# Last layer's weights applied to the normalised rows in the attention pass, not behind the third hop

## The chip, the cores and the metric

One core of one Trainium2 chip runs the whole program; the seven other cores are idle. The metric is the device time of one execution in microseconds (us). Engines: TensorE (PE for its matmuls, PEld for its weight loads), VectorE (DVE), ScalarE (ACT), GpSimd (POOL), SyncE (SP, which here only issues transfers). A transfer can be issued by SP, ACT or POOL. PSUM has eight banks, written by TensorE and read by VectorE and ScalarE.

## The reference, cut to what matters

A graph of 12,500 nodes with 64 features and 212,500 directed edges (every edge both ways, and one loop for each node) goes through four layers; behind each stands a residual add and a layer norm over the features. The last two are what the change touches:

```python
# third layer: h = feat @ weight + h_bias; messages weighed by edge_weight1, summed by destination
x = _layernorm(x + _L2_gnn_ref(x, edge_weight1, src, dst, L2_gnn_weight, L2_gnn_h_bias), axis=-1)

# last layer: three hops over the normalised adjacency with loops added, then a 64 x 64 product
deg  = segment_sum(ones, dst)                    # loops counted
norm = rsqrt(deg)[src] * rsqrt(deg)[dst]
h = x
for _ in range(3):
    h = segment_sum(norm[:, None] * h[src], dst)
x = _layernorm(x + (h @ W + b), axis=-1)
```

The hops mix rows and `W` mixes features, so `W` can be applied in front of the first hop or behind the third.

## The kernel before

**Tiling.** The 12,500 rows are padded to 98 tiles of 128 (`NT`), grouped in 14 blocks of 7 tiles (`NB`, `TB`; 896 rows). Edges lie in 128 groups of 13 x 128 (`GROUPS`, `C`). An early phase builds a dense matrix of edge counts, 98 x 98 tiles of 128 x 128 in fp8, in DRAM (`counts`). A hop is a product of that matrix and the scaled rows. Rows are kept as two fp16 halves (high and low) side by side, so one 128 x 128 matmul carries both. The 1/sqrt(degree) factors are applied as row scalings between hops.

**Attention pass** (third layer). POOL gathers rows by indirect DMA, 13 issues for a group (`gather`, L356; the issue is L366), into one of two slots. VectorE makes weighed one-hot tiles (`place`, L1011; L1018), TensorE multiplies (`att_group`, L962; L967) and VectorE adds the 64 x 128 window to the sums (L1027). POOL may refill a slot once the group that lay there is summed. Destinations are sorted, so blocks of rows become final while the pass still runs: block b when group 12 + 9b - 1 has been added (`BEFORE`, `EACH`). The last of the 14 blocks (`EARLY` = 13) is final only at the end of the pass. For each block an order written out by hand, guarded by one counter `l_turn` (`l2_steps`, L909), runs 15 steps across the engines, in step 0 of its nine groups (`step`, L975 on TensorE and L1043 on VectorE): sums to `sta` (ACT L562), transposed back to rows (PE L536), residual added (DVE L600), layer norm (L566, L569, ACT L573, L576, ACT L579, L582, L586), row kept as residual (ACT L591), row times 1/sqrt(degree) times 4096 (`scaled`, L2031), high half (L923), low half (L926), both kept (ACT L930).

**First hop.** In steps 1 to 7 of a block's groups TensorE multiplies the block's rows with the matching columns of `counts`, two parts in each step (`part_product`, L944; L957), which ACT loads two parts ahead (`part_load`, L915; L919) and VectorE adds up (`part_added`, L1039 and L1041). Step 8 has nothing. For block 13 all this comes behind the pass, with nothing beside it.

**Second hop** (`times_counts`, L868). 98 output tiles, each 98 matmuls (`product`, L857; L863) with one more for the loop (L873). SP loads each tile of `counts` in two halves as TensorE frees them (`counts_in`, L838; L845).

**Third hop** (`turns` with `d_out`, L1631 on TensorE, L1418 on ACT, L2054 on VectorE). The same 98 x 98 matmuls by blocks of 7 tiles (in 3, 2 and 2), with a chain of 16 steps for each block, placed in a period by the table `LAST_AT` (L325): product (steps 1 to 3, PE L863, loop L1533), high and low added (4, DVE L1803), row scaling (5, `last_scaled`, L2035), transposed (6, `node_by_feat`, PE L544), copied to `sta` (7, `take_feat`, ACT L550 and L551), times `W` (8, `times_w`, PE L556), residual added (9, DVE L600), layer norm (10 to 15), result (16, L586), stored by SP (`store_out`, L1192; L1194). Blocks alternate between two sets of banks; the PE steps of one block stand between the tiles of the next.

The edge pass of the second layer, in front of all this, begins with `edges_to_sums_pe` (L1551) and `edges_to_sums_dve` (L1812), where the change adds small steps.

Of the kernel before, what the change touches and what calls it, by code (L numbers as in the profile page):

```python
# [5 lines left out]
P = 128  # L6
N = 12500
E = 212500
H = 64
# [8 lines left out]
TB = 7  # L18
NB = NT // TB
# [40 lines left out]
def gnn_program(nc, x_rows, x_feat, src_idx, dst_idx, src_flat, dst_flat, att, edge_feat, consts, valid, weights,  # L60
# [6 lines left out]
    with ctx:  # L67
# [123 lines left out]
        eps = sb("eps", [P, 1])  # L191

# [92 lines left out]
        l_turn = sem("l2_turn")  # L285

# [23 lines left out]
        def done(ins, d, h):  # L310
# [14 lines left out]
        LAST_AT = {1: 1, 2: 21, 3: 41, 4: 51, 5: 52, 6: 71, 7: 80, 8: 91, 9: 95, 10: 96, 11: 97, 12: 98, 13: 99, 14: 100,  # L325
                   15: 101, 16: 102}
# [581 lines left out]
        L2_STEPS = 15  # L908
# [23 lines left out]
        def early_act(act, b, k, groups):  # L932
# [3 lines left out]
            l2_steps(act, b, [(1, sums_to_sta), *ln_act(4), (11, keep_resid), (15, keep_block(k))])  # L936
# [7 lines left out]
        def part_product(pe, b, k, j, last_block=False):  # L944
# [4 lines left out]
            hold(pe, l_turn, L2_STEPS * b + (16 if last_block else 15))  # L949
# [19 lines left out]

        def early_pe(pe):  # L970
# [3 lines left out]

            def step(b, k, st):  # L975
                if st == 0:
                    l2_steps(pe, b, [(2, feat_by_node)])
                elif st <= NB // 2:
                    for j in (2 * st - 2, 2 * st - 1):
                        part_product(pe, b, k, j)  # L980
# [23 lines left out]
        def early_dve(dve, l2_work):  # L1004
            V.memset(feat[0:H, :], 0.0).then_inc(s_pre, 1)
# [37 lines left out]
            def step(b, k, st):  # L1043
                if st == 0:
                    l2_steps(dve, b, [*l2_work, (13, high_of_block(k)), (14, low_of_block(k))])
                elif st <= NB // 2:
                    for j in (2 * st - 2, 2 * st - 1):
                        part_added(b, j)
# [95 lines left out]
        def _(sp):  # L1144
# [22 lines left out]
            with sp.If(ok > 0):  # L1167
# [24 lines left out]
                def store_out(i, h):  # L1192
                    hold(sp, d_out.turn[h], i * d_out.steps + 1)
# [87 lines left out]
        def _(act):  # L1281
# [127 lines left out]
            with act.If(ok > 0):  # L1409
# [8 lines left out]
                turns(act, d_out, [(7, take_feat), *ln_act(10)], LAST_AT.get, DENSE_PERIOD)  # L1418
# [18 lines left out]
        def _(pe):  # L1437
# [113 lines left out]
            def edges_to_sums_pe(early=False):  # L1551
# [9 lines left out]
                if early:  # L1561
                    pe.wait_ge(s_norm, 4)
                    T.matmul(bank[7][:, 0:H], diag[H:P, :], wts[H:P, W_L2, :], start=True, stop=True).then_inc(s_norm, 1)
                pe.wait_ge(s_eacc[0], 1)
# [55 lines left out]
            with pe.If(ok > 0):  # L1620
# [9 lines left out]
                open_turns(pe, d_out)  # L1630
                turns(pe, d_out, [(1, dense(2, parts[0], 0, 3)), (2, dense(2, parts[0], 3, 5)),  # L1631
                                  (3, dense(2, parts[0], 5, TB)), (6, node_by_feat(1)), (8, times_w(W_L3))],
# [23 lines left out]
        def _(dve):  # L1656
# [155 lines left out]
            def edges_to_sums_dve(n_win, before, early=False):  # L1812
# [3 lines left out]
                if early:  # L1816
# [10 lines left out]
                    for lo in (0, H):  # L1827
                        V.tensor_scalar(diag[H:P, lo:lo + H], ident[H:P, H:P], 1.0 / H, None, ALU.subtract).then_inc(s_norm, 1)
                        V.tensor_copy(w_norm[lo:lo + H, 0, :], ident[lo:lo + H, lo:lo + H]).then_inc(s_norm, 1)
                    dve.wait_ge(s_norm, 5)  # L1830
                    V.tensor_copy(w_norm[:, 1, :], bank[7][:, 0:H]).then_inc(s_norm, 1)
                with dve.Fori(0, ITERS) as i:
# [171 lines left out]
                if early:  # L2004
                    early_dve(dve, [(3, add_resid), *ln_dve(4), (10, ln_scale(1)), (11, scaled)])
# [24 lines left out]
            def scaled(b, h):  # L2030
                return V.scalar_tensor_tensor(nod[:, h, 0, :, :], nod[:, h, 1, :, :], PART_SCALE, by_tile(dinv, b),  # L2031
                                              ALU.mult, ALU.mult)

            def last_scaled(b, h):
                return V.scalar_tensor_tensor(nod[:, h, 1, :, :], nod[:, h, 1, :, :], 1.0 / (PART_SCALE * COUNT_UNIT),  # L2035
                                              by_tile(dinv, b), ALU.mult, ALU.mult)
# [7 lines left out]
            with dve.If(ok > 0):  # L2044
# [9 lines left out]
                turns(dve, d_out, [(4, both_parts(2)), (5, last_scaled), (9, lambda b, h: add_resid(b, h, 3)),  # L2054
                                   *ln_dve(10), (16, result_d)], LAST_AT.get, DENSE_PERIOD)
# [98 lines left out]
```

## Time and profile before

| | us |
|---|---|
| three runs: lowest, median, highest | 7751.47, 7751.79, 7754.62 |
| the profiled execution: its own time | 7756.2 |
| its span (first to last instruction) | 7754.3 |
| attention pass, gathers issued | 4409.2 to 6493.6 |
| first hop behind the pass | 6507 to 6590 |
| second hop | 6597 to 7141 |
| third hop's products | 7146 to 7737 |

The profile gives for each engine what it did and what ended its idle time; the chain of waits follows the program back from its last instruction, and names what released each step. TensorE's granted clock is given as a share of its full 2.4 GHz: 1.00 or 0.50 (1.2 GHz), with values between for a stretch that has both. "x14" behind a line is a count of merged instructions; an fp32 matmul shows as two. The program's time is 1.9 us above the span.

### The profile page before, as it was taken

How to read it: one execution, taken by the hardware profiler on the slowest of the kernel's cores; microseconds unless marked ns; L12 is line 12 of the kernel's file. 1: busy time of each engine (PE TensorE's matmuls, PEld its weight loads, DVE VectorE, ACT ScalarE, POOL GpSimd, SP SyncE). 2: the span in 40 equal slices, each digit the busy share in tenths (PEclk: the TensorE clock that was granted, in tenths of full speed). 3: DMA queues.
4: the chain of work that ended last, by engine and by line, in shares of the span. 5: the costliest groups of instructions: out<-in, count | busy, mean ns of one | idle time of the engine just before them, and what ended most of it. 6: DMA issues, size and time to landing. Idle time of an engine off the chain costs nothing.

```text
span 7754.3 us, 162987 instructions
## 1 busy us (share of the span) xinstructions
PE 5193.7 (67%) x62971; PEld 4676.6 (60%) x62971; DVE 2918.5 (38%) x5181; ACT 1301.6 (17%) x1613; POOL 3566.4 (46%) x3543
## 2 busy tenths in 40 slices
PE   5999989994444444444466336656656656999999
PEld 5999959993222222222255236655555656999999
DVE  6999931112111111111178434444444444111111
ACT  3777730000000000000066300000000000000000
POOL 2111100005777777777765177777777773000000
PEclk9999989996666666666699567777777778999999
DMA  4444408883333333333376113434434434898887
GB/s 118 186 180 184 185 34 263 275 277 101 94 94 95 95 95 95 95 95 95 92 232 194 36 34 104 110 94 110 111 94 111 111 94 139 274 293 281 275 273 242
DMA packets 559744, 1154.73 MB, mean 149 GB/s; under 512 B 155246, under 2 KB 367216, under 8 KB 546464
## 3 DMA queue, kind: packets, MB, share of 16 engines
q1 hardware_dynamic: 234784, 794.54, 32.1%
q10 hardware_dynamic: 215616, 239.17, 9.4%
q0 software_dynamic: 108896, 114.33, 7.3%
q8 instruction: 369, 6.05, 0.3%
q14 instruction: 79, 0.65, 0.0%
HBM read 898.83 MB, written 248.88 MB: 148 GB/s over the span
## 4 chain that ended last, share of the span: by engine, by line
POOL 36%; PE 26%; issue 16%; DVE 2%; ACT 2%; DMA 2%; DVEq 1%; POOLq 0%; ACTq 0%; SPq 0%; PEldq 0%
POOL gath L366 36%; PE banks L863 21%; PE banks L967 2%; DMA gath<-tab_l,idx 1%; DVE area L1898 1%; ACT gath L1387 1%; ACT banks L1384 1%; PE banks L544 1%; PE banks L556 1%; PE banks L1547 1%; PE banks L957 1%; DVEq L1910 0%; DMA gath<-counts 0%; ACT feat L1349 0%; PE banks L1542 0%
## 5 line engine op out<-in xcount | busy, mean ns | idle before, releaser
L366 POOL DMA_INDIRECT gath<-tab_l,idx x3328 | 3149.1, 946 | 2109.7 <-DMA idx<-src_idx 1096.3
L1556 PE MATMUL banks<-area,ones 128*128 128x448 f32 (+1 forms) x1040 | 674.0, 821 | 1205.1 <-DVE area L1840 1205.0
L967 PE MATMUL banks<-oneh,gath 128*64 128x128 f32 x3328 | 697.9, 404 | 891.9 <-DMA gath<-tab_l,idx 891.9
L1556 PEld LDWEIGHTS banks<-area,ones 128*128 128x128 f32 x1040 | 308.6, 312 | 1528.4 <-issue 1527.5
L967 PEld LDWEIGHTS banks<-oneh,gath 128*64 128x64 f32 x3328 | 658.5, 219 | 917.5 <-DMA gath<-tab_l,idx 917.5
L1840 DVE TENSOR_TENSOR area<-gath,banks 128x448 f32<-128x448 f32 (+1 forms) x256 | 138.9, 584 | 1660.1 <-DMA gath<-tab_l,idx 1653.6
L829 ACT CAST wide<-banks 128x784 uint16<-128x784 f32 x784 | 651.4, 858 | 221.9 <-PE banks L786 221.6
L798 PE MATMUL banks<-feat,wide 128*128 128x129 f16 x9604 | 670.7, 220 | 0.3 <-ACT wide L829 0.3
L798 PEld LDWEIGHTS banks<-feat,wide 128*128 128x128 fp8e4 x9604 | 606.3, 97 | 0.6 <-issue 0.5
L863 PE MATMUL banks<-wide,gath 128*128 128x128 f16 x9604 | 557.4, 220 | 20.4 <-DMA gath<-counts 20.4
L863 PEld LDWEIGHTS banks<-wide,gath 128*128 128x128 fp8e4 x9604 | 544.8, 98 | 22.2 <-issue 21.8
L1018 DVE TENSOR_SCALAR oneh<-banks,group_w 128x128 f32<-128x128 f32 x1664 | 542.0, 401 | 36.4 <-DVE group_w L1014 36.4
L863 PE MATMUL banks<-wide,oneh 128*128 128x128 f16 x9604 | 552.3, 219 | 0.0
L863 PEld LDWEIGHTS banks<-wide,oneh 128*128 128x128 fp8e4 x9604 | 539.9, 98 | 1.4 <-issue 1.0
L1363 ACT ACTIVATE area<-area 128x832 f32<-128x832 f32 x128 | 114.7, 896 | 1994.0 <-DVE group_w L1846 1947.0
L1027 DVE TENSOR_TENSOR feat<-feat,banks 64x128 f32 x128 | 35.8, 280 | 1083.8 <-PE banks L967 1082.0
L674 POOL DMA_INDIRECT area<-src_flat,cell_i x25 | 94.4, 3776 | 669.8 <-DVE caught L734 658.7
L753 DVE TENSOR_TENSOR area<-kept 128x6272 f16<-128x6272 f16 x98 | 334.9, 3417 | 29.0 <-ACT kept L817 29.0
L562 ACT COPY area<-feat 64x896 f32 (+1 forms) x14 | 13.1, 938 | 1762.0 <-DVE feat L1027 1649.7
L1597 PE MATMUL banks<-oneh,gath 128*64 128x128 fp8e4 x3328 | 223.3, 222 | 116.7 <-DVE gath L1905 72.2
L957 PE MATMUL banks<-area,gath 128*128 128x128 f16 x4802 | 293.0, 221 | 0.0
L1230 POOL TENSOR_TENSOR area<-area,bn 128x832 f32<-128x832 f32 x128 | 248.1, 1943 | 95.3 <-DMA area<-edge_h 86.6
(257 smaller groups left out, 6542.4 us busy)
## 6 DMA issues: line engine op xcount, KB each, us to landing
gath<-counts SPq DMA_DIRECT2D x294, 784.0 KB, 4.5
oneh<-counts SPq DMA_DIRECT2D x294, 784.0 KB, 4.5
counts<-wide SPq DMA_DIRECT2D x98, 1568.0 KB, 5.2
gath<-counts ACTq DMA_DIRECT2D x98, 784.0 KB, 4.7
area<-counts ACTq DMA_DIRECT2D x98, 784.0 KB, 4.8
area<-edge_feat SPq DMA_DIRECT2D x128, 448.0 KB, 4.3
gath<-tab_l,idx POOLq DMA_INDIRECT x3328, 2.4
edge_h<-area ACTq DMA_DIRECT2D x128, 416.0 KB, 5.1
```

Of the source, the lines that this page charges most:

```text
L366: pool.indirect_dma_start(out=to[:, h, c, 0:H], out_offset=None, in_=table[:, :], in_offset=bass.IndirectOffsetOnAxis(ap=idx[:, slot, c:c ...
L753: V.tensor_tensor(pair_oh[u], field(1, PAIR), numbers(PAIR), ALU.is_equal)
L798: last = T.matmul(bank[4 + u][:, 0:2 * H + 1], slab[u].bitcast(f8)[:, s * P:(s + 1) * P], rows1[:, s, 0:2 * H + 1], start=(s == 0), stop=( ...
L829: S.copy(to.rearrange("p s (b d) -> p b s d", d=2), banks[:, 2 * (g % 2):2 * (g % 2) + 2, :].rearrange("p b (h n) -> p (b h) n", h=2) [:, ...
L863: last = T.matmul(to, tile_in[u].bitcast(f8)[:, s * P:(s + 1) * P], of[:, s, :, :].rearrange("p a f -> p (a f)"), start=(s == 0 and end), ...
L957: last = T.matmul(to, part_in[u].bitcast(f8)[:, t, s * P:(s + 1) * P], block_rows[:, k % 2, s, :, :].rearrange("p a f -> p (a f)"), start= ...
L967: last = T.matmul(window[h][0:H, :], near[:, h, c, :], oneh[:, h, c, :], start=(c == 0), stop=(c == C - 1))
L1018: ins = V.tensor_scalar(oneh[:, h, c, :], iota_p, group_w[:, h, 0, c:c + 1], group_w[:, h, 1, c:c + 1], ALU.is_equal, ALU.mult)
L1230: pool.tensor_tensor(scaled_in[s], values_in[s], bn[:, 1:2, :].to_broadcast([P, C, H]), ALU.mult)\
L1556: ins = T.matmul(bank[n][:, 0:(hi - lo) * H], ones[:, :], src[:, lo:hi, :].rearrange("p c f -> p (c f)"), start=first and lo == 0, stop=la ...
L1597: last = T.matmul(window[h][0:H, :], part[h][:, c, :], onehots_of(msg_oh[s])[:, c, :], start=(part is msg_hi and c == 0), stop=(part is ms ...
L1840: last = V.tensor_tensor(ebuf[:, h, lo:hi, :], gath[:, h, lo:hi, 0:H], edge_p[h][:, 0:hi - lo, half, :], ALU.add)
```

## The change

`W` is applied to the normalised rows of each block in the attention pass, before the first hop, as two steps more on TensorE (transposition, product) and one on ACT, in step 1 of the block's groups; VectorE's scaling of the row then reads the product in PSUM. The parts of the first hop move from steps 1 to 7 to steps 2 to 8 (for block 12, which has only eight groups: three parts in steps 2 and 3, then two). Behind the third hop the transposition, the copy, the product with `W` and their places in the period are gone, and the residual is added from SBUF. Since `W` can enlarge the rows, a scale for the fp16 halves is found from `W` at the start of the edge pass (`w3`). The diff, cut to its core:

```diff
+        w3 = sb("w3", [P, 6])
...
-        LAST_AT = {1: 1, 2: 21, 3: 41, 4: 51, 5: 52, 6: 71, 7: 80, 8: 91, 9: 95, 10: 96, 11: 97, 12: 98, 13: 99, 14: 100,
-                   15: 101, 16: 102}
+        LAST_AT = {1: 1, 2: 21, 3: 41, 4: 51, 5: 52, 6: 53, 7: 54, 8: 55, 9: 56, 10: 57, 11: 58, 12: 59, 13: 60}
+        d_last = Turns("d_last", 13, of=d_out)
...
-        L2_STEPS = 15
+        L2_STEPS = 18
...
-            l2_steps(act, b, [(1, sums_to_sta), *ln_act(4), (11, keep_resid), (15, keep_block(k))])
+            l2_steps(act, b, [(1, sums_to_sta), *ln_act(4), (11, keep_resid), (13, take_feat), (18, keep_block(k))])
...
+        def parts_at(k, st):
+            if k == EARLY or st < 2:
+                return range(0)
+            if k < EARLY - 1:
+                return range(2 * (st - 2), 2 * (st - 1))
+            return range(3 * (st - 2), 3 * (st - 1)) if st < 4 else range(2 * st - 2, 2 * st)
...
+            def rows_by_feat(b, h):
+                hold(pe, c_ev, 2 * NB * b + 3)
+                return node_by_feat(1)(b, h)
+
+            def last_weights(b, h):
+                for t in range(TB):
+                    last = T.matmul(nb(h, 0)[:, t * H:(t + 1) * H], sta[H:P, h, t * P:(t + 1) * P], wts[H:P, W_L3, :],
+                                    start=True, stop=True)
+                return last
+
             def step(b, k, st):
                 if st == 0:
                     l2_steps(pe, b, [(2, feat_by_node)])
-                elif st <= NB // 2:
-                    for j in (2 * st - 2, 2 * st - 1):
-                        part_product(pe, b, k, j)
+                if st == 1 or k == EARLY:
+                    l2_steps(pe, b, [(11, rows_by_feat), (14, last_weights)])
+                for j in parts_at(k, st):
+                    part_product(pe, b, k, j)
...
+            def weighed_rows(b, h):
+                return V.scalar_tensor_tensor(nod[:, h, 0, :, :], nodes(h, 0), w3[:, 4:5], by_tile(dinv, b), ALU.mult, ALU.mult)
...
                 if st == 0:
-                    l2_steps(dve, b, [*l2_work, (13, high_of_block(k)), (14, low_of_block(k))])
-                elif st <= NB // 2:
-                    for j in (2 * st - 2, 2 * st - 1):
-                        part_added(b, j)
+                    l2_steps(dve, b, l2_work)
+                if st == 1 or k == EARLY:
+                    l2_steps(dve, b, [(15, weighed_rows), (16, high_of_block(k)), (17, low_of_block(k))])
+                for j in parts_at(k, st):
+                    part_added(b, j)
...
-                turns(act, d_out, [(7, take_feat), *ln_act(10)], LAST_AT.get, DENSE_PERIOD)
+                turns(act, d_last, ln_act(7), LAST_AT.get, DENSE_PERIOD)
...
                     T.matmul(bank[7][:, 0:H], diag[H:P, :], wts[H:P, W_L2, :], start=True, stop=True).then_inc(s_norm, 1)
+                    pe.wait_ge(s_norm, 6)
+                    pe.wait_ge(s_w3, 1)
+                    T.matmul(bank[7][0:1, H:2 * H], w3[H:P, 0:1], ident[H:P, H:P], start=True, stop=True).then_inc(s_w3, 1)
+                    pe.wait_ge(s_w3, 5)
+                    T.matmul(bank[7][:, P:P + 2], ones[0:1, :], w3[0:1, 2:4], start=True, stop=True).then_inc(s_w3, 1)
...
-                                  (3, dense(2, parts[0], 5, TB)), (6, node_by_feat(1)), (8, times_w(W_L3))],
+                                  (3, dense(2, parts[0], 5, TB))],
                       LAST_AT.get, DENSE_PERIOD, written_out=True)
...
+                    V.tensor_reduce(w3[H:P, 0:1], wts[H:P, W_L3, :], AX.X, ALU.max, apply_absolute_value=True)\
+                        .then_inc(s_w3, 1)
...
+                    dve.wait_ge(s_w3, 2)
+                    V.tensor_reduce(w3[0:1, 1:2], bank[7][0:1, H:2 * H], AX.X, ALU.max).then_inc(s_w3, 1)
+                    dve.wait_ge(s_w3, 3)
+                    V.tensor_scalar(w3[0:1, 3:4], w3[0:1, 1:2], 1e-30, 8.0 / PART_SCALE, ALU.max, ALU.mult).then_inc(s_w3, 1)
+                    dve.wait_ge(s_w3, 4)
+                    V.reciprocal(w3[0:1, 2:3], w3[0:1, 3:4]).then_inc(s_w3, 1)
+                    dve.wait_ge(s_w3, 6)
+                    V.tensor_copy(w3[:, 4:5], bank[7][:, P:P + 1]).then_inc(s_w3, 1)
+                    V.tensor_scalar(w3[:, 5:6], bank[7][:, P + 1:P + 2], 1.0 / COUNT_UNIT, None, ALU.mult).then_inc(s_w3, 1)
...
-            def scaled(b, h):
-                return V.scalar_tensor_tensor(nod[:, h, 0, :, :], nod[:, h, 1, :, :], PART_SCALE, by_tile(dinv, b),
-                                              ALU.mult, ALU.mult)
...
-                turns(dve, d_out, [(4, both_parts(2)), (5, last_scaled), (9, lambda b, h: add_resid(b, h, 3)),
-                                   *ln_dve(10), (16, result_d)], LAST_AT.get, DENSE_PERIOD)
+                turns(dve, d_last, [(4, both_parts(2)), (5, last_scaled), (6, plus_resid), *ln_dve(7), (13, result_d)],
+                      LAST_AT.get, DENSE_PERIOD)
```

## Rows read from the trace of the kernel before

**Rows 1.** Busy time by stretch: second hop, third hop's products. First row: the columns.
```profile
core 0: us, PE busy (x) PEld busy (x) DVE busy (x) ACT busy (x) POOL busy (x), PEclk, DMA share, GB/s
...
6597.00:7141.00 544.00, 543.90 (x9700) 543.88 (x9701) 93.70 (x388) 0.00 (x0) 0.00 (x0) 1.00 0.89 286
7146.00:7737.00 591.00, 590.53 (x10063) 584.75 (x10064) 65.41 (x104) 23.88 (x52) 0.00 (x0) 1.00 0.86 272
```

**Rows 2.** Chain of waits in the third hop: start us, us, what.
```profile
7204.25 1.67 PE banks L544 x14
...
7206.09 5.47 PE banks L863 x98
7211.56 0.06 PE banks L1533
...
7217.09 1.70 PE banks L556 x14
...
7218.95 5.47 PE banks L863 x98
```

**Rows 3.** Chain of waits behind the last product.
```profile
7739.33 0.04 issue
...
7744.05 0.64 DVE area L600
```

**Rows 4.** Timeline behind the pass, block 13: start us, us, instruction, idle before it.
```profile
6521.76 0.62 DVE L2031 SCALAR_TENSOR_TENSOR area<-area,dinv 128x448 f32<-128x448 f32 x1
```

**Rows 5.** Timeline, end of the first layer's product: the same steps behind an idle TensorE.
```profile
1771.91 3.25 PE L544 MATMUL banks<-cst,area 128*64 128x128 f32 x14 [6.82 <-DVE area L586]
...
1776.29 1.77 PE L556 MATMUL banks<-wts,area 64*128 64x64 f32 x14 [1.13 <-ACT area L551]
...
1778.24 0.62 DVE L1786 TENSOR_TENSOR area<-banks,row 128x448 f32<-128x448 f32 x1 [6.38 <-PE banks L556]
```

**Rows 6.** Busy time and granted clock in short stretches (columns as in rows 1).
```profile
6521.00:6522.00 1.00, 0.00 (x0) 0.00 (x0) 0.85 (x2) 0.27 (x1) 0.00 (x0) 0.50 0.00 0
6525.00:6530.00 5.00, 4.88 (x47) 4.91 (x48) 0.00 (x0) 0.00 (x0) 0.00 (x0) 0.50 0.00 0
...
1771.00:1775.00 4.00, 3.09 (x14) 2.85 (x14) 0.82 (x2) 0.56 (x1) 0.00 (x0) 0.50 0.00 0
```

**Rows 7.** The gathers' issues in the attention pass, and what POOL waited for.
```profile
L366 POOL DMA_INDIRECT gath<-tab_l,idx x1664: 940/944/1364, 4409.2 to 6493.6; - x185
...
  issue: 497.0, 1631
...
  PE banks L967: 9.7, 32
```

**Rows 8.** Timeline, step 1 of block 0 (group 13), group 14, refill of its slot.
```profile
4637.59 5.55 PE L967 MATMUL banks<-oneh,gath 128*64 128x128 f32 x26 [9.38 <-DMA gath<-tab_l,idx]
...
4644.66 4.24 DVE L1018 TENSOR_SCALAR oneh<-banks,group_w 128x128 f32<-128x128 f32 x13 [0.65 <-DVE group_w L1014]
...
4654.26 5.75 PE L967 MATMUL banks<-oneh,gath 128*64 128x128 f32 x26 [5.53 <-DMA gath<-tab_l,idx]
...
4669.26 0.95 POOL L366 DMA_INDIRECT gath<-tab_l,idx  x1 [0.30 <-issue]
```

**Rows 9.** Timeline: gathers stretched beside VectorE's steps of a block.
```profile
4784.14 1.08 POOL L366 DMA_INDIRECT gath<-tab_l,idx  x1 [0.30 <-issue]
...
4785.52 1.23 POOL L366 DMA_INDIRECT gath<-tab_l,idx  x1 [0.30 <-issue]
```

**Rows 10.** Timeline, start of the edge pass; above it a scale found in the same way.
```profile
1159.89 0.59 PE L643 MATMUL banks<-cst,top 128*1 128x128 f32 x2 [8.16 <-DVE top L631]
...
1161.83 0.16 DVE L639 COPY scale<-banks 128x2 f32<-128x2 f32 x1 [0.68 <-PE banks L645]
...
1823.00 1.09 DVE L1840 TENSOR_TENSOR area<-gath,banks 128x448 f32<-128x448 f32 x2 [6.59 <-PE banks L1575]
...
1835.06 0.94 POOL L366 DMA_INDIRECT gath<-tab_l,idx  x1 [0.30 <-issue]
```

More of the change, by code:

```diff
@@ L285, in gnn_program @@
         l_turn = sem("l2_turn")
+        s_w3 = sem("last_weights_scale_steps")
         c_in, c_mm, c_ev = p_hop[0].rows_in, sem("part_product"), sem("part_half_added")
@@ L948, in part_product @@
             hold(pe, c_ev, 2 * n + 1)
-            hold(pe, l_turn, L2_STEPS * b + (16 if last_block else 15))
+            hold(pe, l_turn, L2_STEPS * b + (19 if last_block else 18))
             for t in range(TB):
@@ L1004, in early_dve @@
         def early_dve(dve, l2_work):
+            def weighed_rows(b, h):
+                return V.scalar_tensor_tensor(nod[:, h, 0, :, :], nodes(h, 0), w3[:, 4:5], by_tile(dinv, b), ALU.mult, ALU.mult)
+            dve.wait_ge(s_w3, 8)
             V.memset(feat[0:H, :], 0.0).then_inc(s_pre, 1)
@@ L1192, in store_out @@
                 def store_out(i, h):
-                    hold(sp, d_out.turn[h], i * d_out.steps + 1)
+                    hold(sp, d_last.turn[h], i * d_last.steps + 1)
                     sp.dma_start(out[bass.ds((2 * i - 2 + h) * BN, BN), :].rearrange("(t p) f -> p t f", p=P),
@@ L1629, in _ @@
                 pe.wait_ge(h_dve[0], H_STEPS[0])
-                open_turns(pe, d_out)
-                turns(pe, d_out, [(1, dense(2, parts[0], 0, 3)), (2, dense(2, parts[0], 3, 5)),
-                                  (3, dense(2, parts[0], 5, TB)), (6, node_by_feat(1)), (8, times_w(W_L3))],
+                open_turns(pe, d_last)
+                turns(pe, d_last, [(1, dense(2, parts[0], 0, 3)), (2, dense(2, parts[0], 3, 5)),
+                                  (3, dense(2, parts[0], 5, TB))],
                       LAST_AT.get, DENSE_PERIOD, written_out=True)
@@ L2004, in edges_to_sums_dve @@
                 if early:
-                    early_dve(dve, [(3, add_resid), *ln_dve(4), (10, ln_scale(1)), (11, scaled)])
+                    early_dve(dve, [(3, add_resid), *ln_dve(4), (10, ln_scale(1))])
                 else:
@@ L2027, in result @@
                 return ln_scale(0)(b, h)
-            def scaled(b, h):
-                return V.scalar_tensor_tensor(nod[:, h, 0, :, :], nod[:, h, 1, :, :], PART_SCALE, by_tile(dinv, b),
-                                              ALU.mult, ALU.mult)
             def last_scaled(b, h):
-                return V.scalar_tensor_tensor(nod[:, h, 1, :, :], nod[:, h, 1, :, :], 1.0 / (PART_SCALE * COUNT_UNIT),
-                                              by_tile(dinv, b), ALU.mult, ALU.mult)
+                return V.scalar_tensor_tensor(nod[:, h, 1, :, :], nod[:, h, 1, :, :], w3[:, 5:6], by_tile(dinv, b), ALU.mult,
+                                              ALU.mult)
             def result_d(b, h):
```

## Prediction, made before the changed kernel was run

> **What bounds the kernel now.** The busy time by stretch comes first. In the third hop TensorE works 590.5 of 591 us at full clock, while the transfers are busy 0.86 of the time; the second hop does the same product in 544 us, with the transfers busier, 0.89, and TensorE still without a gap [rows 1]. So the third hop is bound by TensorE, and 47 us of it are not the product. The chain of waits shows what they are: between tiles of 5.47 us stand the transposition and the product with W, in line on one engine, with no wait around them [rows 2]. The attention pass is different: 1664 gathers are issued one behind the other, each 944 ns with 0.30 us in front of it, and where TensorE is named as what ended POOL's wait, the idle time is that same 0.30 us (9.7 us in 32 times) [rows 7]. POOL's own issues set the pace there, 16.2 us for a group of 13, and TensorE has time to spare. The change moves work from the one place to the other, except for block 13, which stands behind the pass.
>
> **What it removes in the third hop.** From the start of the transposition to the next tile's 98 matmuls are 7206.09 - 7204.25 = 1.84 us, of which 0.06 us is the loop's matmul, which every tile has: 1.78 us. For the product with W it is 7218.95 - 7217.09 - 0.06 = 1.80 us [rows 2]. Together 3.58 us for each block. Thirteen of the 14 blocks have both in the line of TensorE: 13 x 3.58 = **46.5 us**, which agrees with the 47 us between the hops. ACT's copies (L550, L551) and the wait between both steps lie beside other tiles and are worth nothing there. Nothing late takes the place: VectorE's steps of a block, without transposition and product, run beside the 38.7 us of the next block's seven tiles, and SP's queue keeps its order (a block's store is issued behind the loads of the block after the next).
>
> The last block has the two steps in its chain, with nothing beside them: from the end of the row scaling at 7739.33 to the residual add at 7744.05 [rows 3]. The residual add stays, as fast from SBUF. **4.7 us** go.
>
> **What it adds behind the attention pass.** Block 13 gets the same three steps between norm and scaling, exposed. Now VectorE goes on from the norm to L2031 at 6521.76 [rows 4]; afterwards TensorE must transpose, ACT copy, TensorE multiply, and only then VectorE scales, reading PSUM. The two ends: at full clock the three take 4.7 us, as at the end of the program [rows 3]; but here TensorE's granted clock is 0.50 when they would start [rows 6]. The nearest rows are the last block of the first layer, where TensorE has also idled for 6.8 us: the transposition takes 3.25 us at clock 0.50 [rows 5, 6], the product afterwards 1.77 us, and from the start of the first to VectorE's next step it is 1778.24 - 1771.91 = 6.33 us [rows 5]. I take **6.3 us**. If the product is slow too, it is 1.7 us more (8.0 us). It could also be less: the first hop's parts now start at clock 0.50 for 5 us [rows 6], and would take half of that at full clock; if the added matmuls keep the clock up, 2.5 us come back, on top of the full-clock price 4.7 - 2.5 = 2.2 us. ACT's L591 is on the copy's queue in front of it, but takes its turn while TensorE transposes.
>
> **What it adds inside the pass**, 13 times. In step 1 TensorE follows `att_group` with the two products, and stands between them for ACT's copy: 4.7 to 6.3 us by the same rows. Behind it in the queue stands the next `att_group`, and for that POOL waits. In block 0 the group of step 1 ends at 4637.59 + 5.55 = 4643.14 and the next rows are there at 4654.26 [rows 8]: 11.1 us, now filled with two parts of the first hop, which move away, to steps 2 to 8. The added steps fit, with 4.8 us over. Even if they didn't, POOL refills the slot of that next group only at 4669.26, while the group is summed at 4654.26 + 5.75 = 4660.01 [rows 8]: 9.2 us more. Both covers together are 14 us. The parts in steps 2 to 8 meet the same covers as now; block 12's three in a step cost one part more (some 3 us of TensorE) twice, inside the 9.2 us. VectorE's new wait for the product stands behind `place` (4644.66 to 4648.9 [rows 8]); the product is finished about then, so little waits behind it. ACT has only its copy and the kept halves in the turn, and issues the next parts' loads afterwards, for step 2, with two parts already loaded. Price: **0**.
>
> One thing touches POOL directly. Beside VectorE's scaling and halves, two gathers take 1.08 and 1.23 us instead of 0.944 [rows 9]: 0.43 us for a block. In the whole pass, 4409.2 to 6493.6 is 2084.4 us, against 1663 x 1.248 = 2075 at the undisturbed pace: some 9 us of stretching [rows 7]. The moved steps meet other gathers, so this can change both ways; I take 0, with bounds from -9 (all gone) to +9 (twice as much). The Trainium skill ("SBUF — State Buffer", Who interferes with whom) says that a VectorE instruction with two SBUF inputs contends with a GpSimd instruction that reads SBUF, and one with a single SBUF input doesn't; the new scaling reads PSUM, so by this rule its share goes, for which the first of the two gathers gives at most 13 x 0.14 = 1.8 us, and the sum would be 2 us lower. I keep the row's 0, since these rows don't say which of the three VectorE steps does the stretching.
>
> **The scale of W** at the start of the edge pass: two small matmuls and six small VectorE steps. A like chain took from 1159.89 to 1161.99, 2.1 us [rows 10]. Behind it on TensorE stand the sums and the first edge product, so VectorE's first add slips from 1823.0 by some 3 us; POOL needs that slot at 1835.1 [rows 10]. Cover 11 us; price **0**, and 3 us if the cover were gone.
>
> **The sum**, against the profiled execution's own 7756.2 us: 7756.2 - 46.5 - 4.7 + 6.3 = 7711.3 us. The median of the runs, 7751.8, stands 4.4 us below that execution, so the forecast is **7707 us**, 0.6% faster.
>
> **The rivals.**
> *The third hop becomes bound by transfers.* The same bytes must come in 544.5 in place of 591 us, with the stores of the result among them: 0.86 x 591 / 544.5 = 0.93 of the time busy. The second hop ran at 0.89 without a wait [rows 1]; no row shows 0.93. If 0.89 were the ceiling, the hop would take 0.86 x 591 / 0.89 = 571 us, and the time would be 7733 us; if nothing could be gained, 7753 us. For it speaks the narrow margin, against it that TensorE shows no wait at 0.89 at all. The Trainium skill ("DMA: Bandwidth & Descriptors", Specifications) speaks for it: transfers under 512 B don't reach line rate, and the result's rows are 256 B; the share of 0.86 holds such stores already. Chance 0.06.
> *TensorE holds up the pass: slower.* If the added steps in step 1 waited for something of the next group, `att_group` would be late by a period of 16.2 us or more, and POOL would stand. It decides from the point where the turn takes over 14 us in place of 4.7 to 6.3; a loss of a whole group in each of 13 blocks costs 13 x 16.2 = 211 us, 7918 us in all, and the gain is eaten up from 17.5 us a turn on (14 + 45 / 13). For it speaks that three engines' queues are tied together in one order; against it that each step named waits only for work of step 0, which now ends in the gap. Chance 0.02.
>
> **How the numbers follow.** Forecast 0.92, rivals 0.06 and 0.02. A measurement of this kernel can tell about 0.2%, 15.5 us, from no change: faster means under 7736. The forecast and half of the transfer rival are faster: 0.95; the other half is the same, 0.03; the second rival is slower, 0.02. The range: 7697 us with the added chain at its lower end (-4) and two thirds of the stretching gone (-6), 7721 us with the chain at its upper end (+2), the stretching doubled (+9) and the runs' own spread (3).
>
> **What would show it.** Right: in the third hop's chain, tiles of 5.47 us with only 0.06 us between them, 544 to 546 us in all, the transfers busy 0.92 to 0.94; the residual add 0.1 us behind the row scaling in the last block; behind the pass a transposition near 3.3 us and some 6.3 us more between L586 and the scaling; the gathers still with 0.30 us in front of each, over 2084 us within 9. Wrong: waits of the third hop's matmuls for `counts`; idle times of POOL over 0.30 us that end on TensorE; a transposition of 1.7 us, which would make me 1.6 us too high.

## The result and the profile after

The changed kernel takes 7705.2 us (median of 4 runs, 7703.0 to 7715.0) where the kernel before takes 7753.1 us (4 runs, 7751.5 to 7754.6): ratio 0.9941, 95% interval 0.9923 to 0.9958. It is 47.9 us faster; forecast were 7707 us and 44.8 us. The execution whose profile is shown took 7707.3 us with a span of 7705.4 us, against 7756.2 and 7754.3 us before.

The busy time by stretch, second hop and third hop's products of the changed kernel (columns as in rows 1):

```profile
6601.00:7144.00 543.00, 543.00 (x9700) 542.99 (x9697) 93.69 (x388) 0.00 (x0) 0.00 (x0) 1.00 0.89 286
7149.00:7693.00 544.00, 543.98 (x9701) 543.80 (x9699) 66.19 (x104) 11.41 (x26) 0.00 (x0) 1.00 0.92 295
```

The third hop has come down to the second hop's length [rows 1]. The transfers are busy 0.92 of it, and TensorE still has no gap. The chain of waits in the third hop has tiles and the loop's matmul, nothing else; in [rows 2] 1.67 and 1.70 us stood between some of them:

```profile
7156.81 0.06 PE banks L1558
7156.87 5.47 PE banks L865 x98
7162.34 0.06 PE banks L1558
7162.40 5.47 PE banks L865 x98
7167.87 0.06 PE banks L1558
```

At the end of the chain the residual add (L1840) follows the row scaling (L2072) after 0.14 us, where [rows 3] have 4.7 us:

```profile
7687.51 5.49 PE banks L865 x98
...
7693.13 1.10 DVE area L1833
...
7694.36 0.69 DVE area L2072
...
7695.19 0.64 DVE area L1840
```

Behind the pass, the timeline of block 13: norm (L588), transposition (L546), product with W (L990), scaling (L1026). In [rows 4] the scaling follows the norm at once. The two matmul groups take 3.22 us each; the two rows of busy time under the timeline give their granted clock, 0.50 for both:

```profile
6510.13 0.63 DVE L588 TENSOR_TENSOR area<-area,ln 128x448 f32<-128x448 f32 x1
...
6511.05 3.22 PE L546 MATMUL banks<-cst,area 128*64 128x128 f32 x14 [5.60 <-DVE area L588]
...
6515.49 3.22 PE L990 MATMUL banks<-wts,area 64*128 64x64 f32 x14 [1.22 <-ACT area L553]
...
6518.87 0.68 DVE L1026 SCALAR_TENSOR_TENSOR area<-banks,w,dinv 128x448 f32<-128x448 f32 x1 [8.11 <-PE banks L990]
```

```profile
6511.10:6514.20 3.10, 3.10 (x14) 2.77 (x14) 0.00 (x0) 0.34 (x1) 0.00 (x0) 0.50 0.00 0
6515.60:6518.60 3.00, 3.00 (x14) 2.92 (x14) 0.00 (x0) 0.00 (x0) 0.00 (x0) 0.50 0.00 0
```

The gathers' issues, with what POOL waited for, answer to [rows 7]: no new wait on TensorE (8.2 us in 27 times, again the usual 0.30 us each), but the longest issue and the span of them all are a little shorter.

```profile
L368 POOL DMA_INDIRECT gath<-tab_l,idx x1664: 940/944/1344, 4407.9 to 6485.8; - x185
...
  issue: 498.6, 1636
...
  PE banks L969: 8.2, 27
```

Cut into stages, all profiled executions compare like this. The times are differences of starts and ends read from the timelines: **lead** up to the first gather's issue; **pass** from the first to the last issue; **turn** from the end of the last attention group to block 13's first part; **parts** from there to VectorE's addition of the bias to the residual rows (L1723 in the changed kernel); **bias** from there to hop 2's first product; third hop's products; **tail** behind them. **Stretch** is, over all issues of the pass longer than 0.985 us, the sum of what they take beyond 0.944.

```
                       lead    pass  stretch  turn  parts  bias   hop 3  tail
before                4409.2  2084.4   8.2    18.3   65.1   7.0   590.8  17.0
changed               4407.9  2077.9   2.0    26.0   71.3   7.0   544.2  12.4
changed, once more    4409.6  2080.2   4.2    26.0   65.6   7.0   544.0  12.6
e1_no_weights         4412.4  2085.0   9.0    19.2   70.7   7.0   544.3  12.5
e2_back_in_hop3       4412.5  2077.3   1.2    26.0   64.0   7.0   594.6  12.5
e3_not_block13        4409.1  2079.1   3.2    18.7   68.5   7.0   544.2  12.5
e4_filled             4412.3  2079.3   3.3    23.1   67.8   7.0   544.4  12.6
e5_hold_short         4407.7  2079.8   3.8    26.1   66.6   7.0   544.4  12.6
e6_hold_long          4405.2  2086.1   3.4    26.0   71.3   7.1   544.2  12.5
e7_scale_from_sbuf    4409.0  2082.9   6.9    26.0   71.3   7.0   544.1  12.5
e8_fold_late          4413.0  2080.1   4.1    26.0   67.8   0.4   544.3  12.6
e9_low_later          4409.0  2082.0   6.0    18.6   63.8   7.0   589.8  17.0
e11_fold_late_filled  4406.3  2078.5   2.6    23.0   70.6   0.4   544.2  12.5
```

Two columns scatter where the program is the same: the lead by 8 us, the parts by 7 us. A single execution can't show an edit of a few us in its total; its stages can.

### The profile page after: what moved, and what is told of

The parts are those of the page before. It is cut to its first block, busy times and chain, and to the rows that moved or that the text cites. A ratio compares the mean times of both kernels' runs of the same rounds, so it can differ in the third digit from the quotient of the medians.

```text
span 7705.4 us, 163027 instructions
## 1 busy us (share of the span) xinstructions
PE 5169.4 (67%) x62975; PEld 4660.3 (60%) x62975; DVE 2922.4 (38%) x5187; ACT 1301.5 (17%) x1613; POOL 3559.2 (46%) x3543
## 4 chain that ended last, share of the span: by engine, by line
POOL 36%; PE 25%; issue 16%; DVE 2%; ACT 2%; DMA 2%; DVEq 1%; POOLq 0%; ACTq 0%; SPq 0%; PEldq 0%
POOL gath L368 36%; PE banks L865 21%; PE banks L969 2%; DMA gath<-tab_l,idx 1%; DVE area L1939 1%; ACT gath L1412 1%; ACT banks L1409 1%; PE banks L959 1%; PE banks L1572 1%; DVEq L1951 0%; PE banks L546 0%; PE banks L558 0%; ACT feat L1374 0%; DMA gath<-counts 0%; PE banks L1567 0%
## 5 line engine op out<-in xcount | busy, mean ns | idle before, releaser
L969 PE MATMUL banks<-oneh,gath 128*64 128x128 f32 x3328 | 674.6, 394 | 843.8 <-DMA gath<-tab_l,idx 843.8
L969 PEld LDWEIGHTS banks<-oneh,gath 128*64 128x64 f32 x3328 | 638.4, 213 | 866.5 <-DMA gath<-tab_l,idx 866.3
L575 ACT ACTIVATE area<-area 128x448 f32<-128x448 f32 x56 | 32.3, 577 | 1758.3 <-DVE area L571 1706.0
```

The lines of the kernel that those rows point to most:

```text
L969: last = T.matmul(window[h][0:H, :], near[:, h, c, :], oneh[:, h, c, :], start=(c == 0), stop=(c == C - 1))
```

## The experiments

All edits are made to the changed kernel, but for e9. Ratios are to the kernel before, run beside each, with their 95% interval. "+" and "-" mark lines put in and taken out; "..." marks lines left out here.

**e2_back_in_hop3.** Both products stand in the third hop again, 14 blocks of them, with results that nobody reads. The pass keeps its own.

```diff
                 def work(b, h):
+                    if k == 2 and first == 3:
+                        for t in range(TB):
+                            T.matmul(nb(h, 2)[H:P, t % 4 * P:(t % 4 + 1) * P], resid[:, TB * b + t, :], ident,
+                                     start=True, stop=True)
+                    if k == 2 and first == 5:
+                        for t in range(TB):
+                            T.matmul(nb(h, 3)[:, t * H:(t + 1) * H], sta[H:P, h, t * P:(t + 1) * P], wts[H:P, W_L3, :],
+                                     start=True, stop=True)
```

> The changed kernel with the 14 matmul groups of transposition and product issued again in the third hop, between the tiles where they stood, for all 14 blocks and read by nobody. Theory (TensorE bounds the third hop, and every microsecond in its line counts): 14 x 3.58 = 50 us slower than the changed kernel, some 7755 us, and the third hop's products back at 594 us. Rival (the hop was freed by something else, such as the shorter chain of steps or ACT's copies): under 20 us slower, 7725 us or less.

7756.3 us (7752.9 to 7763.4), ratio 1.0004, 0.9995 to 1.0013. The whole gain is gone and the third hop is at 594.6 us, 50.4 more than in the changed kernel: 3.60 us for each of 14 blocks. Its chain shows the two (here L1557 and L1561) in line again:

```profile
7202.41 5.47 PE banks L865 x98
7207.88 1.67 PE banks L1557 x14
7209.55 0.16 PE banks L1566
7209.72 5.47 PE banks L865 x98
...
7220.72 1.70 PE banks L1561 x14
```

So the gain is TensorE's time in the third hop, and no wait or transfer took part of it back; the rival (under 20 us) is refuted.

**e1_no_weights.** No product with W anywhere; the rows are scaled from SBUF in step 1.

```diff
-                if st == 1 or k == EARLY:
-                    l2_steps(pe, b, [(11, rows_by_feat), (14, last_weights)])
...
-                    l2_steps(dve, b, [(15, weighed_rows), (16, high_of_block(k)), (17, low_of_block(k))])
+                    l2_steps(dve, b, [(15, plain_rows), (16, high_of_block(k)), (17, low_of_block(k))])
```

> The changed kernel with the last layer's weights left out (the product with W isn't computed: no transposition, no copy, no product; the rows are scaled from SBUF in step 1 as they are). It has the removal without the addition. Theory: the addition costs only what stands behind the pass, so this run is faster than the changed kernel by the 8.0 us from the norm's end to the scaling, and by up to 6 us more if the first hop's parts behind the pass find the higher clock again: 7691 to 7699 us against 7705. Rival, the addition also costs time inside the pass, 3.6 us or so for each of 13 blocks: 7650 to 7660 us.

7704.2 us (7701.5 to 7711.9), ratio 0.9935, 0.9922 to 0.9949: hardly less than with W. Block 13's turn is 6.8 us shorter (8.0 were expected), and the pass is 7.1 us longer than in the first profile of the changed kernel and 4.8 longer than in the second, back at the length of before, which neither theory had. Something in the pass had been gained that was not in the sum.

**e3_not_block13.** W is left out for block 13 alone.

```diff
-                if st == 1 or k == EARLY:
+                if st == 1 and k != EARLY:
                     l2_steps(pe, b, [(11, rows_by_feat), (14, last_weights)])
...
+                    l2_steps(dve, b, [(15, plain_rows if k == EARLY else weighed_rows), (16, high_of_block(k)), (17, low_of_block(k))])
```

> The changed kernel with W applied to blocks 0 to 12 only; the rows of block 13, whose turn stands behind the pass, are scaled from SBUF without the product. Theory (inside the pass the three steps are free, the whole price is block 13's): the same as the run without any weights, within 4 us, 7691 to 7699 us. Rival (inside the pass they cost too): near the changed kernel, 7702 us or more, or at least 10 us above the run without weights.

7700.4 us (7697.9 to 7701.4), ratio 0.9930, 0.9917 to 0.9944. The turn is 18.7 us, 7.3 less: that is the price of block 13 by a run, against 7.8 by the two profiles (26.02 and 18.26 before rounding). The total lies between the theory's 7691 to 7699 us and the rival's 7702, and settles nothing by itself; the pass does: with W in blocks 0 to 12 it takes 2079.1 us, not longer than without any W (2085.0 in e1).

**e4_filled.** Unused fp16 matmuls keep TensorE busy around block 13's steps.

```diff
             def step(b, k, st):
+                if k == EARLY:
+                    fill(26)
                 if st == 0:
                     l2_steps(pe, b, [(2, feat_by_node)])
...
+                if k == EARLY:
+                    fill(76)
+                    l2_steps(pe, b, [(11, rows_by_feat)])
+                    fill(16)
+                    l2_steps(pe, b, [(14, last_weights)])
+                    fill(60)
+                elif st == 1:
                     l2_steps(pe, b, [(11, rows_by_feat), (14, last_weights)])
```

> The changed kernel with idle stretches of TensorE in block 13's turn filled with fp16 matmuls into a bank that nobody reads (26 before the transposition back, 76 behind it, 16 during ACT's copy, 60 behind the product with W). Theory (the clock at 0.50 doubled the two added matmul groups, and its falls in the first hop's parts behind the pass cost 6 to 9 us more): the turn from the norm to the scaling falls from 8.1 to 5 us, the parts keep clock 1.00, and the run is 8 to 13 us faster than the changed kernel, 7692 to 7697 us. Rival (the parts behind the pass are paced by their loads, whatever the clock): 3 us faster at most.

7706.1 us (7704.9 to 7709.0), ratio 0.9939, 0.9925 to 0.9953: nothing in the total, where the theory had 8 to 13 us and the rival 3 at most. In the profile the transposition takes 1.72 and the product 1.74 us at granted clock 1.00, in place of 3.22 each at 0.50, and the turn is 3.0 us shorter, just their difference. The lead was 4.4 us longer in that execution. So the half clock costs the turn 3 us; that the parts behind it would profit too is not borne out (67.8 us, inside their scatter).

**e5_hold_short, e6_hold_long.** 120 or 340 unused matmuls behind the product with W in step 1 of blocks 0 to 12.

```diff
                     l2_steps(pe, b, [(11, rows_by_feat), (14, last_weights)])
+                if st == 1:
+                    fill(120)
...
```

> 120 unused matmuls of 128x128 in fp16 (0.058 us each at the full clock, 7 us in all) stand on TensorE behind the product with W in step 1 of each of blocks 0 to 12, ahead of the parts' products and the next attention group. Theory (TensorE has some 14 us of cover between one attention group and the next gathered group, of which the moved step takes 4.8): nothing is held up, the pass stays at 2078 +-2 us and the time within 4 us of the changed kernel (7703 to 7709). Rival (the moved step already uses up the cover, so that whatever is added to it is on GpSimd's path): 13 x 7 = +90 us, 7790 to 7800.

> The same with 340 unused matmuls, 20 us a block at the full clock. Theory (cover of 14 us, 4.8 of it used by the moved step, 9 left): some 11 us a block come through, 13 x 11 = +140 us, between +50 (the ring of gathered groups lends one group more, once a block) and +150; the pass at 2130 to 2230 us. Rival (no cover left): 13 x 20 = +260 us. Other rival (the cover is several groups deep): nothing, within 5 us.

e5: 7707.4 us (7706.6 to 7709.0), ratio 0.9939, 0.9924 to 0.9955, with POOL's waits on TensorE unchanged at 8.2 us in 27 times. e6: 7714.3 us (7709.3 to 7715.1), ratio 0.9946, 0.9931 to 0.9961; some 9 us more than the changed kernel and 7 more than e5, far below what was expected. In the timeline of one block the fillers (L996) end as the next group begins, and the gather that refills that group's slot comes after 0.93 us of idle time in place of 0.30; below it, POOL's waits over the whole pass:

```profile
4789.86 19.16 PE L996 MATMUL banks<-ident_h 128*128 128x128 f16 x340
...
4808.95 3.05 PE L969 MATMUL banks<-oneh,gath 128*64 128x128 f32 x26
...
4812.81 0.94 POOL L368 DMA_INDIRECT gath<-tab_l,idx  x1 [0.93 <-PE banks L969]
```

```profile
  issue: 497.7, 1628
...
  PE banks L969: 15.7, 35
```

The cover behind the step is thus 19.16 - 0.63 = 18.5 us in this block (0.63 is the idle time beyond 0.30). The prediction had 14 us on top of the added step; the expectation counted the step into the 14 by mistake and so was lower still. Of the 4.5 us between 14 and 18.5, 2.7 are the group itself: held up, it ran in 3.05 us at granted clock 1.00, with TensorE busy until its start, and not in the 5.75 us of [rows 8], where TensorE had idled for 5.53 us and the granted clock was 0.52.

**e7_scale_from_sbuf.** Every step and wait stays, but the scaling reads the normalised rows from SBUF.

```diff
-                return V.scalar_tensor_tensor(nod[:, h, 0, :, :], nodes(h, 0), w3[:, 4:5], by_tile(dinv, b), ALU.mult, ALU.mult)
+                return V.scalar_tensor_tensor(nod[:, h, 0, :, :], nod[:, h, 1, :, :], w3[:, 4:5], by_tile(dinv, b), ALU.mult, ALU.mult)
```

> Everything of the changed kernel stays, with its waits, but the scaling reads the normalised rows from SBUF and leaves TensorE's product with W in PSUM unread, so that the last layer's weights are left out of the result. In the changed kernel none of the 8 gathers that were issued while the scaling ran was stretched, in the kernel before 12 of 12 were. Theory (a gather's issue is stretched while VectorE works with both inputs in SBUF, and which operations it meets depends on when they fall): 8 or so stretched issues come back at the scaling, 0.13 to 0.28 us each, +1 to +2.3 us, the pass at 2079 to 2081 us. Rival (the whole gain of the pass, 6.5 us, comes from the source being PSUM): the pass back at 2084 to 2085 us. Other rival (the source is nothing to it, the timing is all): the pass at 2077 to 2079 and no stretched issue at the scaling.

7711.1 us (7708.9 to 7717.0), ratio 0.9944, 0.9931 to 0.9958. The pass takes 2082.9 us, 5.0 and 2.7 more than in the two profiles of the changed kernel; that is over the theory's 2081 and under the 2084 of the first rival. The scaling stretches five issues (1.54 us), and two more that began within 0.05 us ahead of it (1.14 us). What the theory lacked is the subtraction of the low part (L928): it stretches 11 issues (2.67 us), where in the changed kernel it stretches 4 and 6 (0.73 and 1.31 us), with no edit to it. The timeline of one block shows why:

```profile
4794.39 0.67 DVE L1026 SCALAR_TENSOR_TENSOR area<-area,w,dinv 128x448 f32<-128x448 f32 x1
4794.70 1.18 POOL L368 DMA_INDIRECT gath<-tab_l,idx  x1 [0.30 <-issue]
4795.20 0.62 DVE L925 CAST area<-area 128x448 f16<-128x448 f32 x1
4795.97 0.62 DVE L928 TENSOR_TENSOR area<-area 128x448 f16<-128x448 f32 x1
4796.18 1.23 POOL L368 DMA_INDIRECT gath<-tab_l,idx  x1 [0.30 <-issue]
```

The issue that met the scaling ends at 4795.88, 0.82 us behind the scaling's end at 4795.06, and the next one begins 0.30 us later: 1.12 us behind the scaling. The subtraction lies from 0.91 to 1.53 us behind it, so that next issue always falls inside. This is called the lock below: one stretched issue fixes where the next ones fall, and so which later step they meet. It holds for 7 of 7 blocks here; in e1, where the scaling also reads SBUF, for 10 of 10; and in the kernel before for 12 of 12, where [rows 9] are such a pair. In the changed kernel the same block has the scaling's source in `banks`; it is met by no issue here. The cast has one input and does nothing to the issue that meets it, and the subtraction is met 0.07 us from its end:

```profile
4793.65 0.94 POOL L368 DMA_INDIRECT gath<-tab_l,idx  x1 [0.30 <-issue]
4794.00 0.67 DVE L1026 SCALAR_TENSOR_TENSOR area<-banks,w,dinv 128x448 f32<-128x448 f32 x1
4794.82 0.62 DVE L925 CAST area<-area 128x448 f16<-128x448 f32 x1
4794.89 0.94 POOL L368 DMA_INDIRECT gath<-tab_l,idx  x1 [0.30 <-issue]
4795.59 0.62 DVE L928 TENSOR_TENSOR area<-area 128x448 f16<-128x448 f32 x1
4796.14 0.94 POOL L368 DMA_INDIRECT gath<-tab_l,idx  x1 [0.30 <-issue]
```

In the changed kernel's two profiles 7 and 9 issues begin while the scaling runs (the expectation has 8), and none is stretched.

The other profiles say the same. Where the scaling reads SBUF (before, e1, e7, e9) the stretch is 6.0 to 9.0 us and the subtraction stretches 8 to 13 issues; where it reads PSUM (the nine others), 1.2 to 4.2 us and 0 to 6 issues, and none of the 67 issues that begin while that scaling runs is stretched.

**e9_low_later.** The kernel before, with an unused operation between high and low part.

```diff
-            return lambda b, h: V.tensor_tensor(block_rows[:, k % 2, :, 1, :], nod[:, h, 0, :, :],
-                                                block_rows[:, k % 2, :, 0, :], ALU.subtract)
+            def work(b, h):
+                V.tensor_reduce(aside[:, 0:4], nod[:, h, 0, 0:4, :], AX.X, ALU.max)
+                return V.tensor_tensor(block_rows[:, k % 2, :, 1, :], nod[:, h, 0, :, :],
+                                       block_rows[:, k % 2, :, 0, :], ALU.subtract)
+            return work
```

> The kernel before, with one unused operation of VectorE with one input (a maximum over 4 of the 7 tiles, some 0.4 us) set between a block's high and low parts, so that the low part's subtraction starts some 0.45 us later; all else stays. Theory (lock: a gather's issue that begins while the scaling runs starts over when the scaling ends, so the next one begins 1.1 us behind the scaling's end, which is always inside the subtraction at 0.9 to 1.5 us, and is stretched as well): with the subtraction at 1.35 to 1.97 us it meets none of these issues, its 12 stretched issues (3.5 us in all) fall to 3 or fewer, and the pass goes from 2084.4 to 2080.5 to 2082 us, while the scaling still stretches 9 or more. Rival (each operation with both inputs in SBUF meets an issue by chance, whatever came before it): the subtraction meets about half of 13 and stretches some 4 to 7 of them, by 1 to 2 us, and the pass is at 2082 to 2084 us. The time itself, lower by 2 to 4 us, lies within what the runs scatter.

7751.0 us (7745.8 to 7757.7), ratio 0.9998, 0.9988 to 1.0007; the pass at 2082.0 us, the end of both ranges. The count misses: the subtraction (here L929) stretches 8 issues, not 3 or fewer, and the scaling only 3, not 9. So the theory failed by its counts. Block by block the lock is there, though, with another first link (why that link is another here was not found). In 3 blocks the scaling stretches an issue, and in none of these is the delayed subtraction met. In 8 others the norm's last operation (L587) stretches one, and two issues later comes the subtraction, 8 times of 8:

```profile
4782.81 0.62 DVE L587 TENSOR_TENSOR area<-area,ln 128x448 f32<-128x448 f32 x1
4782.92 1.33 POOL L367 DMA_INDIRECT gath<-tab_l,idx  x1 [0.30 <-issue]
...
4784.56 0.94 POOL L367 DMA_INDIRECT gath<-tab_l,idx  x1 [0.30 <-issue]
...
4785.55 0.61 DVE L929 TENSOR_TENSOR area<-area 128x448 f16<-128x448 f32 x1
4785.81 1.17 POOL L367 DMA_INDIRECT gath<-tab_l,idx  x1 [0.30 <-issue]
```

From L587's end at 4783.43 the next issues come 1.13 and 2.38 us later, and the second one meets the delayed subtraction. Meetings by chance, about half, would hardly give 8 of 8 and 0 of 3.

**e8_fold_late.** The addition of the bias moves behind the signal that lets hop 2 start.

```diff
-        def hop_dve(dve, k, to):
+        def hop_dve(dve, k, to, behind_start):
 
             dve.sem_inc(h_red[k - 1], 2)
+            behind_start()
...
-                fold_bias(R_B3)
+                hop_dve(dve, 1, 0, lambda: fold_bias(R_B3))
                 dve.wait_ge(s_fold, 3)
-                hop_dve(dve, 1, 0)
```

> The changed kernel, with the addition of the bias to the residual rows (one operation of VectorE over all 98 tiles, 6.6 us) set behind the signal that lets hop 2's matmuls start, in place of ahead of it. Theory: hop 2's first tile starts some 7 us earlier, the addition lies beside its first two tiles (5.5 us each, two banks), and the time falls by 6 to 7 us, to 7698 to 7700. Rival: VectorE falls behind at the start of hop 2, TensorE waits there for the third tile's bank and the gain shrinks to under 2 us.

7703.0 us (7695.7 to 7705.3), ratio 0.9931, 0.9917 to 0.9944. By the medians 2 us, by the stages 6.6 us; the lead was 5 us longer in the profiled execution. Inconclusive by itself, hence the next two, run beside each other.

**e10_after_again, e11_fold_late_filled.** The changed kernel once more, and the edits of e8 and e4 together.

> The changed kernel once more, unaltered, beside the one that follows, on one chip. Every theory expects 7705 us, within 3.

> The changed kernel with the addition of the bias behind the signal that starts hop 2, and with unused matmuls in TensorE's idle time around block 13's steps. Theory (the 6.6 us that the addition stood ahead of hop 2 and the 3 us by which the fillers shorten block 13's turn are both on the chain that sets the end, and what the single run with the late addition showed, 2 us, was the scatter of the stretch ahead of the first gather): 8 to 10 us faster than the changed kernel in the same call, 7695 to 7697. Rival (half of it is given back, the first tile of hop 2 running at half clock and the parts behind the pass ending by their loads): 2 to 5 us faster, 7700 to 7703.

7705.0 us (7702.9 to 7708.4), ratio 0.9937, 0.9924 to 0.9951, and 7696.0 us (7693.6 to 7702.8), ratio 0.9928, 0.9914 to 0.9941. The difference of the medians is 9.0 us, and no run of the one lies among those of the other, though the nearest two are 0.1 us apart. e11 is the fastest of all the kernels here. In its profile the turn and the bias are together 9.6 us shorter than in e10's; the parts are 5.0 us longer and lead and pass 5.0 us shorter, both inside what these scatter. The timeline shows the addition (L1736) beside hop 2's first tile, and TensorE's second tile follows with no wait. The first runs 7.23 us, 1.6 us longer than the second; but without the edit it takes 7.33 and 6.95 us (the changed kernel's two profiles), so nothing is given back there:

```profile
6588.47 6.68 DVE L1736 TENSOR_TENSOR resid<-resid,row 128x6272 f32<-128x6272 f32 x1
...
6588.85 7.23 PE L865 MATMUL banks<-feat,gath 128*128 128x128 f16 x98
...
6595.97 5.63 PE L865 MATMUL banks<-feat,oneh 128*128 128x128 f16 x98
6596.23 0.29 DVE L889 TENSOR_REDUCE area<-banks 128x64 f32<-128x128 f32 x1 [1.07 <-PE banks L865]
```

## Why the prediction was right

**The third hop, 46.5 us: right.** 590.8 - 544.2 = 46.6 us between the profiles, and e2 takes 50.4 us for 14 blocks back. The step that carried the argument, comparing the third hop with the second hop [rows 1], was enough.

**The tail, 4.7 us: right.** 17.0 - 12.4 = 4.6 us.

**Block 13, 6.3 us: mis-sized.** It is 7.8 us (7.3 by e3); between the norm and the scaling alone it is 8.0 us more than before. The mis-sized term is the product with W: the prediction took 1.77 us for it, as behind the first layer [rows 5], and it ran at half clock too, 3.22 us. That is the upper bound of 8.0 us that the prediction named, and e4 measures the clock's share, 3.0 us.

**The steps inside the pass, 0: right, with more room than thought.** The cover is 18.5 us by e6, not 14.

**The scale of W, 0: right.** VectorE's first add comes 10.15 us behind TensorE's first matmul of that stretch (1824.59 and 1814.44) where it came 7.54 us behind it (1823.00 and 1815.46), so the slip is 2.6 us of the 3 priced, and GpSimd's issues around it keep their 0.30 us.

**Stretched gathers, 0: wrong by 4 to 6 us, inside the bounds.** The pass is 6.5 and 4.2 us shorter in the two profiles of the changed kernel. Pass less stretch is 2075.9 to 2076.2 us in every row of the table but e6, where POOL waited for TensorE; so the stretch is the whole difference. The step that failed is keeping the row's 0 because three steps of VectorE couldn't be told apart; the row's own two issues were 0.14 and 0.29 us too long, the first beside the scaling, the second beside the subtraction. The scaling itself gave 1.55 us in 12 issues before and nothing after; the subtraction went from 3.46 us to 0.73 and 1.31 in the two profiles, and the norm's L569 (now L571) from 2.77 to 0.98 and 1.32; against that, the norm's last operation, L586 (now L588), had 0.42 and has 0.28 and 1.61. The subtraction's share is explained by the lock of e7: the scaling no longer sets the issues behind it. Why L571 stretches less is open: it stays at 0.6 to 0.8 us in e1 and e7, where the scaling reads SBUF again, and is 0.6 in e9, where it stands as before, so its 2.77 us may belong to that one execution. The Trainium skill ("SBUF — State Buffer", Who interferes with whom) says that a VectorE instruction with two SBUF inputs contends with a GpSimd instruction that reads SBUF (an issue here reads its row numbers from `idx`). The trace agrees: all 220 issues over 0.985 us in the 13 profiles meet a step with both inputs in SBUF, and the same scaling does it from SBUF (e7) and not from PSUM. The 2 us that the prediction worked out by this rule were the scaling's own share alone; the subtraction's share, by lock, came on top.

**The transfers as a bound: refuted.** The share is 0.92 and TensorE is busy 543.98 of 544 us. **TensorE holding up the pass: refuted** by e5, and by e6 for anything under 18.5 us in the block shown.

**What the sum doesn't hold.** The parts took 6.2 us longer in the first profile of the changed kernel and 0.5 us in the second; e2, with the same code there, has 64.0. That is scatter of an execution and not the change. The landing and summing of the last group were 2.9 and 2.3 us shorter than the 13.4 us before; e9, with the code of before there, has 11.9, so some of that is scatter too. What is left of it was not tried.

The spans of the two profiles differ by 48.9 us. The sum's own terms, as measured, give 46.6 + 4.6 - 7.8 = 43.4; the pass gives 6.5 more, the last group 2.9, and the lead, the second hop and the way to the third together 2.4, while the parts take 6.2 back. What the sum left out thus came to 11.8 us one way and 6.2 the other, and block 13 cost 1.5 more than forecast. That the total came within 4 us of the forecast is in part luck; the third hop's 46.6 us is not.

## What to carry to other kernels

A step in line on the engine that bounds a stage is worth its whole time there, and it is free in a stage where that engine waits for another, as far as the next user of the same buffer reaches; read that cover from the refill of the slot, not from the next wait. What can't be moved under cover, such as the last block's turn, is to be priced at the clock that the engine has after idling. And where an experiment's effect is smaller than the scatter of a stage it doesn't touch, compare stages, not totals.

## What was not expected of the hardware

An indirect gather's issue that begins while VectorE works on 128x448 with both inputs in SBUF can end 0.82 us behind that operation's end, in place of 0.944 us behind its own start: all 220 stretched issues of the 13 profiles end 0.81 to 0.83 us behind it. Not every meeting stretches: an issue that begins within some 0.04 us of the operation's start keeps its 0.94 us (but 4 that so met the scaling from SBUF, in e1 and e7, were stretched), and one in its last 0.12 us ends no later than alone. Since undisturbed issues follow in a rhythm of 1.25 us, one such meeting decides which later operations are met: 12 of 12 times in the kernel before, 8 of 8 in e9. One scaling's source thus moved the pass by 3 to 5 us (e7).

Keeping TensorE busy with unused matmuls halved the time of the two small products at once (3.22 to 1.72 and 1.74 us, e4), and a group held up by 19 us of such work ran in 3.05 us (e6). In the parts behind the pass the granted clock differed between executions with the same code, 0.86 in the first profile of the changed kernel (71.3 us) and 0.94 in e2 (64.0 us); what decides that was not found. Fillers ahead of the parts didn't keep it up: with them it was 0.92 in e4 (67.8 us) and 0.88 in e11 (70.6 us).
